# Skip term on TensorE, decay times B-C on GpSimd, and logits four tiles ahead in a kernel of eight layers

### What is the reference?

```python
# layer 4 (chunks of 128 rows, 4 heads of 64, state of 64)
z, xBC, dt = split(x @ W_in)
xBC  = silu(conv_b + sum(xp[:, k:k + L, :] * conv_w[:, k] for k in range(4)))
xh, Bmat, Cmat = split(xBC)
dt   = softplus(dt + dt_bias);  dA = dt * -exp(A_log)
Lmat = exp(segsum(dA));         xdt = xh * dt
Y_diag = einsum('bcln,bcsn,bhcls,bcshp->bclhp', Cc, Bc, Lmat, xdt)
states = einsum('bcln,bhcl,bclhp->bchpn', Bc, decay_states, xdt)
Y_off  = einsum('bcln,bchpn,bhcl->bclhp', Cc, prevs, exp(A_cum))   # prevs: scan over chunks
Y = (Y_diag + Y_off + xh * D) * silu(z)                            # xh * D is the skip term
out = rmsnorm(Y) * norm_w @ W_out @ W_lin + b_lin

# layer 8, its head
weights = softmax((x @ W_x + b_x) @ W_slice / temperature)         # per head, over 64 slices
norm, tokens = sum(weights over rows), weights.T @ h
```

### Which lines change?

- The sum that VectorE made of y and the skip term, and the GpSimd product x times D, go. TensorE adds two products per chunk to the same PSUM bank: the convolved x, not turned, with a 128x128 matrix that has D on its diagonal. GpSimd builds the two matrices ahead of the stage.
- The product of the decay with the masked B-C (`mix`) goes from VectorE to GpSimd, between the decayed x and the next triangle; the one for the next group's first chunk stands at the end of GpSimd's group.
- Convolved x is kept in two buffers by the parity of the group, since TensorE reads it until the chunk's end.
- The slice layer's logits are issued four tiles ahead and not three.

```diff
-        conv_raw = part(4 * 516).rearrange("p (q n) -> p q n", q=4)
-        conv = part(4 * 512).rearrange("p (q n) -> p q n", q=4)
+        conv_raw = part(3 * 516).rearrange("p (q n) -> p q n", q=3)
+        conv = part(3 * 512).rearrange("p (q n) -> p q n", q=3)
...
-        x_skip = part(2 * DI).rearrange("p (b n) -> p b n", b=2)
+        skip_diag = part(2 * P).rearrange("p (q c) -> p q c", q=2)
+        conv_x = [expert_in[:, 0:1024].rearrange("p (q n) -> p q n", q=2), part(1024).rearrange("p (q n) -> p q n", q=2)]
...
# TensorE, turn
-                    pe.transpose(ps[:, 4 + i % 2, q * P:(q + 1) * P], conv_out[:, q, i * P:(i + 1) * P], ident[:, :])
+                    pe.transpose(ps[:, 4 + i % 2, q * P:(q + 1) * P], conv_x[(g + 1) % 2][:, q, i * P:(i + 1) * P],
+                                 ident[:, :])
...
# TensorE, body
                     for h in range(NH):
-                        mm = pe.matmul(ps[:, i % 2, h * HD:(h + 1) * HD], mixm[:, i % 2, h * P:(h + 1) * P],
-                                       x_dt[:, i % 2, h * HD:(h + 1) * HD], start=True, stop=True)
+                        pe.matmul(ps[:, i % 2, h * HD:(h + 1) * HD], mixm[:, i % 2, h * P:(h + 1) * P],
+                                  x_dt[:, i % 2, h * HD:(h + 1) * HD], start=False, stop=False, skip_group_check=True)
+                    for q in range(2):
+                        mm = pe.matmul(ps[:, i % 2, q * P:(q + 1) * P], conv_x[g % 2][:, q, i * P:(i + 1) * P],
+                                       skip_diag[:, q, :], start=False, stop=True, skip_group_check=True)
                     mm.then_inc(S("m_y_parts"), 1)
...
# GpSimd
+            def mix(g, i):
+                pool.wait_ge(S("m_cb_masked"), g + i // 4 + 1)
+                on_chunk(pool, g, "m_decay", i)
+                on_chunk(pool, g, "m_y_parts", i - 2)
+                pool.tensor_tensor(mixm[:, i % 2, :].rearrange("p (h l) -> p h l", h=NH),
+                                  decay[:, i % 2, :].rearrange("p (h l) -> p h l", h=NH),
+                                  cb_masked[:, i % 4, :].unsqueeze(1).to_broadcast([P, NH, P]), ALU.mult)\
+                    .then_inc(S("m_mix"), 1)
...
-                    on_chunk(pool, g, "m_y_skip", i - 2)
-                    pool.tensor_tensor(x_skip[:, i % 2, :].rearrange("p (h d) -> p h d", h=NH), x3,
-                                       small_in[:, 2, :].unsqueeze(2).to_broadcast([P, NH, HD]), ALU.mult)\
-                        .then_inc(S("m_x_skip"), 1)
...
+                    if i < 3:
+                        mix(g, i + 1)
                     if not (last and i >= 2):
                         tri_times(g, i + 2)
...
+                if not last:
+                    mix(g, 4)
...
# VectorE, silu
-                    if q == 0:
-                        on_chunk(dve, g, "m_turned", 3)
+                    if q == 0 and g:
+                        on_chunk(dve, g - 1, "m_y_parts", 3)
...
# VectorE, masked
+                if g is not FIRST:
+                    on_chunk(dve, g, "m_mix", 3)
...
# VectorE, body
-                    if i < 3:
-                        mix(g, i + 1)
...
-                    on_chunk(dve, g, "m_x_skip", i)
                     on_chunk(dve, g, "m_yT_turned", i - 2)
                     on_chunk(dve, g, "m_square", i - 2)
-                    dve.tensor_tensor(y_b[:, :], y_b[:, :], x_skip[:, b, :], ALU.add).then_inc(S("m_y_skip"), 1)
...
                     masked(g)
-                    mix(g, 4)
...
# slice layer, TensorE
-            for i in range(3):
+            for i in range(4):
                 logits(i)
...
-                if i + 3 < NT:
-                    logits(i + 3)
+                if i + 4 < NT:
+                    logits(i + 4)
...
# GpSimd, ahead of the Mamba layer
+                    pool.wait_ge(S("x_updates"), need["gnn1"])
+                    for q in range(2):
+                        pool.tensor_tensor(skip_diag[:, q, :].rearrange("p (h d) -> p h d", h=2),
+                                           ident[:, :].rearrange("p (h d) -> p h d", h=2),
+                                           small_in[:, 2, 2 * q:2 * q + 2].unsqueeze(2).to_broadcast([P, 2, HD]),
+                                           ALU.mult).then_inc(S("m_diag"), 1)
```

More of the change, by code:

```diff
@@ L978, in program @@
         CHUNKS = ["m_turned", "m_rows", "m_tri_dA", "m_segsum", "m_decay", "m_mix", "m_x_dt", "m_x_decayed",
-                  "m_x_skip", "m_y_parts", "m_state_new", "m_state", "m_y_sum", "m_y_skip", "m_y_gated",
+                  "m_y_parts", "m_state_new", "m_state", "m_y_sum", "m_y_gated",
                   "m_yT_turned", "m_yT", "m_out", "m_y_rows", "m_square"]
@@ L1059, in mamba_tensor @@
             front(FIRST)
+            pe.wait_ge(S("m_diag"), 2)
             def body(g, last):
@@ L1148, in rows @@
                         on_chunk(act, g, "m_state_new", i)
-                        on_chunk(act, g, "m_x_skip", i)
+                        on_chunk(act, g, "m_x_decayed", i)
                     act.copy(xb_rows[:, i, :], ps[:, 4 + i % 2, 0:DI + NS]).then_inc(S("m_rows"), 1)
@@ L1246, in mamba_pool @@
             tri_times(0, 1)
+            mix(0, 0)
             mamba_groups(pool, body)
@@ L1306, in silu @@
                         on_chunk(dve, g, "m_y_parts", 3)
-                dve.scalar_tensor_tensor(conv_out[0:P if q < 2 else NS, q, :], conv_tanh[rows, at, :], 1.0, conv[rows, at, :],
+                out = conv_x[(g + 1) % 2][:, q, :] if q < 2 else conv_out[0:NS, q, :]
+                dve.scalar_tensor_tensor(out, conv_tanh[rows, at, :], 1.0, conv[rows, at, :],
                                          ALU.add, ALU.mult).then_inc(S("m_conv"), 1)
@@ L1315, in masked @@
                 dve.wait_ge(S("m_cb_masked"), g + 2)
[L1317 to L1323, removed]
             for q in range(NQ):
@@ L1330, in mamba_vector @@
             masked(FIRST)
-            mix(0, 0)
             dve.wait_ge(S("m_carry"), 1)
@@ L1357, in body @@
                     dve.wait_ge(S("m_y_a"), g * 4 + (i + 1))
-                    on_chunk(dve, g, "m_y_skip", i - 1)
+                    on_chunk(dve, g, "m_y_gated", i - 1)
                     dve.tensor_tensor(y_b[:, :], y_a[:, :], ps[:, b, 0:DI], ALU.add).then_inc(S("m_y_sum"), 1)
@@ L1362, in body @@
                     on_chunk(dve, g, "m_y_sum", i)
-                    on_chunk(dve, g, "m_x_skip", i)
                     on_chunk(dve, g, "m_yT_turned", i - 2)
                     on_chunk(dve, g, "m_square", i - 2)
-                    dve.tensor_tensor(y_b[:, :], y_b[:, :], x_skip[:, b, :], ALU.add).then_inc(S("m_y_skip"), 1)
                     if not last and i < NQ:
                         tap(g, i, 1)
-                    on_chunk(dve, g, "m_y_skip", i)
                     dve.tensor_tensor(y_gated[:, b, :], y_b[:, :], z_gate[:, bass.ds(g * 4 + i, 1), :], ALU.mult)\
@@ L1544, in program @@
         last = {name: NT + 2 for name in CHUNKS} | {
-            "m_conv_in": NQ * NG, "m_conv_raw": NQ * NG, "m_conv_seed": NQ * NG, "m_conv_tap": 9 * NG,
+            "m_conv_in": NQ * NG, "m_diag": 2, "m_conv_raw": NQ * NG, "m_conv_seed": NQ * NG, "m_conv_tap": 9 * NG,
             "m_conv_tanh": NQ * NG, "m_conv": 4 * NG, "m_cb": NG, "m_cb_masked": NG, "m_halo": NQ * (NG - 1),
@@ L1989, in _ @@
                 if s == "mamba":
+                    pool.wait_ge(S("mamba_loaded"), 16 * 10)
+                    pool.wait_ge(S("x_updates"), need["gnn1"])
[4 more added lines that the diff above has]
+                                           ALU.mult).then_inc(S("m_diag"), 1)
                     add_to_rows(pool, NORMS[s], b_lin, "m_x_bias", "bias_loaded", 1)
```

### Where does the old version spend its time?

The page is one execution under the profiler, slowest core; times in us unless marked ns, Lnnn a source line. Parts: engine busy times, 40 slices in busy tenths (PEclk is TensorE's granted clock), DMA queues, the critical chain, the costliest instruction groups (busy, mean ns, idle before and its releaser), DMA issues.

```text
span 984.3 us, 15506 instructions
## 1 busy us (share of the span) xinstructions
PE 907.5 (92%) x5615; PEld 740.5 (75%) x5615; DVE 702.2 (71%) x1417; ACT 574.4 (58%) x969; POOL 194.2 (20%) x196
## 2 busy tenths in 40 slices
PE   5998999989989888887999999999999999997898
PEld 5998778869976555555667887778789999963567
DVE  3897699848977886863455677777547888987651
ACT  5786888648746443423017888888565688823230
POOL 3001132000012585542200122120000000036600
PEclk9999999979999998878999999999988999999989
DMA  9930243100000000001003111111000000013001
GB/s 195 213 62 1 102 161 107 44 1 1 1 2 1 1 1 1 1 3 42 1 1 113 65 65 65 64 65 56 1 1 1 1 2 1 2 27 141 1 1 44
DMA packets 29707, 40.75 MB, mean 41 GB/s; under 512 B 4704, under 2 KB 25840, under 8 KB 27312
## 3 DMA queue, kind: packets, MB, share of 16 engines
q1 hardware_dynamic: 21312, 31.38, 9.7%
q0 software_dynamic: 8320, 8.39, 5.2%
HBM read 46.97 MB, written 1.18 MB: 49 GB/s over the span
## 4 chain that ended last, share of the span: by engine, by line
PE 72%; DVE 11%; issue 6%; POOL 6%; ACT 3%; DMA 2%; POOLq 0%; SPq 0%; DVEq 0%; ACTq 0%
PE ps L731 25%; PE ps L457 22%; PE ps L1443 4%; PE ps L323 3%; DMA adjT<-in_adjT 2%; POOL big L1754 2%; PE ps L1682 1%; PE ps L428 1%; DVE h_parts L859 1%; PE ps L761 1%; PE ps L1085 1%; POOL big L1217 1%; PE ps L757 1%; DVE stats L273 1%; POOL big L1748 1%
## 5 line engine op out<-in xcount | busy, mean ns | idle before, releaser
L457 PE MATMUL ps<-G,big 128*128 128x129 f32 x2048 | 236.6, 276 | 3.9 <-DVE big L609 3.7
L457 PEld LDWEIGHTS ps<-G,big 128*128 128x128 f32 x2048 | 232.8, 193 | 5.4 <-DVE big L609 5.3
L609 DVE SCALAR_TENSOR_TENSOR big<-big,F,adjT 128x512 f32<-128x512 f32 x256 | 183.6, 747 | 34.1 <-PE ps L457 14.1
L521 ACT ACTIVATE big<-ps,KF 128x512 f32<-128x512 f32 x256 | 158.6, 699 | 25.8 <-DVE big L609 22.4
L731 PE MATMUL ps<-h_parts,w_parts 128*128 128x512 f32 x576 | 163.4, 393 | 3.4 <-DVE h_parts L859 3.4
L731 PE MATMUL ps<-hT_parts,w_parts 128*128 128x512 f32 x576 | 163.4, 394 | 0.0
L859 DVE TENSOR_TENSOR h_parts<-big,h_parts 128x1024 fp32r<-128x1024 f32 x96 | 124.7, 1299 | 49.6 <-ACT h_parts L801 49.5
L796 ACT ACTIVATE big<-ps,b_T 128x512 f32<-128x512 f32 x192 | 131.4, 687 | 38.6 <-PE ps L731 38.6
L731 PEld LDWEIGHTS ps<-h_parts,w_parts 128*128 128x128 f32 x576 | 106.5, 188 | 30.8 <-DVE h_parts L859 5.9
L731 PEld LDWEIGHTS ps<-hT_parts,w_parts 128*128 128x128 f32 x576 | 109.3, 191 | 23.1
L801 ACT CAST h_parts<-big 128x1024 fp32r<-128x1024 f32 x96 | 100.9, 1051 | 4.5 <-ACT big L796 0.3
(11 more groups left out here) (300 smaller groups left out, 1215.4 us busy)
## 6 DMA issues: line engine op xcount, KB each, us to landing
big<-comb_L SPq DMA_DIRECT2D x16, 1024.0 KB, 4.8
adjT<-in_adjT POOLq DMA_DIRECT2D x8, 1024.0 KB, 30.8
expert_in<-in_L_ffn_W SPq DMA_DIRECT2D x16, 256.0 KB, 5.0
adjT<-in_L_hyinT SPq DMA_DIRECT2D x1, 2336.0 KB, 10.0
expert_in<-in_L_ffn_W SPq DMA_DIRECT2D x16, 128.0 KB, 4.5
x<-in_x SPq DMA_DIRECT2D x4, 256.0 KB, 4.1
adjT<-in_L_hyoutT SPq DMA_DIRECT2D x1, 1024.0 KB, 4.9
out<-x SPq DMA_DIRECT2D x4, 256.0 KB, 2.3
```

The costliest lines, as they stand in the source:

```text
L457: mm = pe.matmul(ps[:, b0 + i // 2, i % 2 * VC:(i % 2 + 1) * VC], PR[:, j % SLOTS, i * P:(i + 1) * P], G[:, sign, j, :], start=(j == 0 and ...
L521: act.activation(scaled[:, j % AHEAD, :], ps[:, 6 + k % 2, :], ACT.Identity, bias=0.0, scale=KF[:, sign, j:j + 1]).then_inc(S("scaled"), 1)
L609: dve.scalar_tensor_tensor(PR[:, j % SLOTS, :], scaled[:, j % AHEAD, :], F[:, sign, j:j + 1], adjT[:, j, c * 512:(c + 1) * 512], ALU.min i ...
```

### How long did it take before?

| what | value |
| --- | --- |
| time, median of 3 runs | 982.5 us (979.52 to 982.83) |
| profiled execution: its own time / its span | 986.15 us / 984.3 us |
| busy share of the span: PE, DVE, ACT, POOL | 92%, 71%, 58%, 20% |
| mean granted TensorE clock | 0.957 of full speed |
| state-space chunks: first and last product of L1085 | 320.8 us and 434.6 us |
| one 128x128 product in float32, L1073, 350 to 382 us | 287 ns mean |
| slice tiles: first and last product of L1748 on the chain of waits | 878.01 us and 922.22 us |

### What was predicted before the run?

The prediction took mostly VectorE to bound the state-space loop. From 982.5 us it took 8 us (net 2 us per group) and 3.5 us in the slice loop, giving 971 us, range 961 to 981.

### Faster or slower?

The kernel needs nearly the same time, 0.38% more.

The kernel after takes 985.7 us (median of 19 runs, 979.29 to 993.07), the kernel before, run beside it, 983.41 us (19 runs). The ratio is 1.0038, with an interval of 1.002 to 1.0055: 0.4% slower, where 971 us had been forecast. The profiled execution has its own time at 988.59 us and a span of 986.2 us.

A forecast was written before the change was run, and what follows sets the result against it.

The forecast's parts named there:

- VectorE bounds the loop; two products and three sums per group end last, some 3.3 us.: State-space loop: of four products and four sums taken from VectorE per group, only these lie on the path, 3.3 us.
- GpSimd gets one of 512 elements, 1.40 us; with TensorE's products I charge 1.2 us per group.: State-space loop: GpSimd swaps a 256-element product (1.73 us) for this; group-head delay and TensorE's added products cost 1.2 us per group.
- The head that was charged: Group's head, state-space loop: moved product stands ahead of x times dt on GpSimd; 1.2 us per group together with TensorE's products.
- Slice loop, "3.5 us": Slice loop: logits four ahead end VectorE's 2.17 us wait for logits, up to 1.8 us per pair, counted as 3.5 us.
- The other side: State-space loop: every chunk waits for GpSimd's stretched product, 3 us per group net, 991 us; slower by over 0.5%: 0.11.
- 0.72 on the faster side: Whole kernel: chance of 0.72 given to a time faster by over 0.5%.

### Why was the prediction wrong?

The main cause of the slower time is the product of decay and B-C on GpSimd. With that product put back on VectorE, and everything else of the change kept, the kernel took 977.03 us, a ratio of 0.9922 to before (0.9898 to 0.9946); with it on GpSimd the ratio is 1.0038 (1.002 to 1.0055). The move costs 1.16%, 11.4 us, and eats what the other two parts give: logits four tiles ahead alone measured 0.9938 (6.1 us off), and the skip term on TensorE added 0.16% (1.6 us, within the uncertainty). Sum: -6.1 - 1.6 + 11.4 = +3.7 us, the measured 0.38%; it comes out by construction, since each term is a difference of two of these ratios. A second pair says the same of the cause: with the skip term left on GpSimd and VectorE, the product's move cost 1.30%, 12.8 us.

- **"VectorE bounds the loop; two products and three sums per group end last, some 3.3 us."** VectorE was busy 26.8 of the 32 us from 350 to 382 us, so the premise holds roughly. It lost 23.8 us of work, but its busy time fell by 14.2 us only: taps of the convolution, activations and the adding of the layer's output to x became longer. Moving the skip term alone gave 1.6 us, where three sums in each of four groups are 5 us; the time of TensorE's added products has to be taken off that. So this term was too big.
- **"GpSimd gets one of 512 elements, 1.40 us; with TensorE's products I charge 1.2 us per group."** This is the step that failed. The product itself measured 1.36 us on average over the stage, as charged. What was not charged is what it does to VectorE: the forecast counted the two engines' lists as if they ran side by side, though its own row of the skip product (1.73 us mean of four, one of them 4.65 us, where an undisturbed one takes 0.61 us) showed that they don't. With the price right, the product's move should have been put at a loss of 2.9 us per group, not at a gain of about 1 us. The head that was charged cost little: x times dt now starts 2.2 us after the mask of B-C and not 1.0 to 1.3 us ahead of it, but from the mask to the first scaling of y the first group takes 5.85 us where it took 3.98 us, and the other three take no longer than before.
- **How the price comes about.** In the second chunk of groups 2 and 3 a tap, an activation and four adds to x took 1.76, 1.52 and 2.70 us while GpSimd products ran, in place of 0.74, 0.68 and 1.13 us before; in group 2 that chunk grew from 6.24 to 9.82 us. With the real product on VectorE and a GpSimd product of the same size that nobody reads, the same three durations came back, and the kernel took 998.04 us, 22 us more than without it. With a fill of the same length, which reads nothing, 12.5 of the 22 us were gone: the tap beside the fills took 0.74 us in both groups. So reading at the same time is shown to be one part of the price. The other 9.5 us are those of a longer GpSimd list. A part of that is again a collision in the one trace of that kernel, since the fill left the next GpSimd product to meet the adds in group 2 (3.49 us) and the activation in group 3 (1.52 us); how much is later arrival of x times dt and the triangles at TensorE was not separated. Both shares were measured with the product kept on VectorE besides, so they show what the price is made of, not how the 11.4 us divide.
- The Trainium skill, page "SBUF — State Buffer", section "Who interferes with whom", says that a VectorE instruction with two inputs in SBUF contends with a GpSimd instruction that reads SBUF, and not with one that only writes it. By that rule taps, activations and adds (two inputs in SBUF) are hit, and VectorE's operations that read PSUM are not: the trace agrees, the scaling of y from PSUM takes 0.41 us in both kernels, beside GpSimd work or not, and the fill left the tap at 0.74 us.
- **What goes with the clock.** All these prices are between medians, and within one kernel the time falls as TensorE's mean granted clock rises: the kernel after took 992.73 us in a run at 0.955 and 979.29 us in one at 0.974. The median of this clock was 0.958 before (17 runs), 0.962 with logits four ahead alone, 0.967 after and 0.970 with the product back on VectorE. Single executions at 0.960 had spans of 982.3 us before, 987.3 us after and 982.1 us with the product back. At one clock, then, the product's move is a loss still, but of 5.2 us; and the skip term on TensorE is a loss too, of some 4 us: logits four ahead alone had spans of 976.2 to 976.7 us at 0.962, and the estimate takes 1.4 us off for the clock, by the two runs of the kernel after. Of the extra product's price the reading is 9 to 11 us at 0.957 (spans of 995.7 and 996.8 us against 985.6 to 986.6 us with the fill, which ran on another chip), and the longer list 1.1 us at 0.960 (983.2 against 982.1 us). Whether the kernels themselves bring about their clocks isn't shown by any run.
- **Why it was free before.** The GpSimd skip product stood 4.65 us at that very spot (362.07 to 366.72 us) while VectorE ran at full pace: GpSimd lost the conflict, and no engine waited for that product. After the change VectorE loses it. Why the turn falls to the other engine isn't shown by any run.
- **Slice loop, "3.5 us".** Right: 48.7 to 45.1 us in the traces, 3.6 us; the run alone measured 6.1 us with an interval of 2.9 to 9.3 us.
- **The other side, "991 us, 3 us per group net, because GpSimd's product is stretched by VectorE's taps".** The price was close (2.9 us per group for the product, about 2.5 us with the 1.6 us of the skip term), the mechanism half right: the product on GpSimd was hardly stretched (1.36 us on average, 1.26 to 1.51 us each), and VectorE's operations were. The measured 0.4% lies within 0.5%, which had been given a chance of 0.17, and a slower kernel beyond that 0.11; its own rows, which showed the collisions, spoke against 0.72 on the faster side.

### What carries over to other kernels?

In this kernel, moving an operation from VectorE to GpSimd was not a move to a free engine, since both read SBUF: 1.4 us of GpSimd work cost 0.7 us net per chunk. Before such a move, list the VectorE operations with two inputs in SBUF that will run beside it, and count what they may lose. A GpSimd operation with a mean far over its shortest time (1.73 against 0.61 us) was the sign here that the two engines already collide; ask who loses now, and who will after. Try the parts of a bundle one by one: here one part alone was worth 0.6% and another ate it. And compare runs near one granted clock as well as by their medians: here the product's move is 11.4 us by the one and 5.2 us by the other.

### What was not expected of the hardware?

GpSimd and VectorE took turns by whole operations: in the second chunk of group 2 a tap of 0.74 us took 1.76 us beside a GpSimd product of 1.43 us. Before, one GpSimd operation of 0.61 us stood for 4.65 us while VectorE went through some ten operations (361.92 to 366.50 us). So either engine can be the one that loses time to the same conflict.

The skip products' price hangs on TensorE's granted clock, which fell within the stage. Four of them at two stretches of after:

```profile
351.41 0.66 PE L1091 MATMUL ps<-big 128*128 128x128 f32 x4
```

```profile
423.98 1.17 PE L1091 MATMUL ps<-big 128*128 128x128 f32 x4
```

Over 418 to 445 us the granted clock has a mean of 0.75 of full speed, a mix of the two levels 1.2 and 2.4 GHz, and over 412 to 437 us of before 0.73. There, in the last group, which has no taps and in which VectorE waits for TensorE, a chunk took 7.06 and 6.75 us after where it took 6.10 and 5.82 us before. With the skip term put back on GpSimd and VectorE, and the product of decay and B-C left on GpSimd, that group took 22.4 us from its mask to its last scaling of y (clock 0.70), as before the change (22.2 us, 0.69); with the skip term on TensorE it took 24.4 us (0.72), in the kernel after and in the one with the extra product alike. So the skip products cost some 2 us in this one group, more than the 1.2 us that the forecast charged per group for them and the head together. The medians of the whole kernel don't show it. With the product back on VectorE the group ran at 0.91 and took 19.6 us.
